# A graph layer's second product in one level of Strassen's seven-product form, with the sums of relu blocks on GpSimd

**Trace summary.** The page is one execution under the profiler, slowest core; times in us unless marked ns, Lnnn a source line. Parts: engine busy times, 40 slices in busy tenths (PEclk is TensorE's granted clock), DMA queues, the critical chain, the costliest instruction groups (busy, mean ns, idle before and its releaser), DMA issues.

```text
span 2124.0 us, 27637 instructions
## 1 busy us (share of the span) xinstructions
PE 2015.5 (95%) x10965; PEld 1117.2 (53%) x10967; DVE 955.9 (45%) x1152; ACT 537.8 (25%) x738; POOL 671.6 (32%) x798
## 2 busy tenths in 40 slices
PE   6589999999999999999999999999999999999997
PEld 5244555755555555645454545454545555554644
DVE  5768565231313232329494949494942313222210
ACT  1441303041413222231313131414130313223130
POOL 1733222243333333332423232323232232223100
PEclk9999999899999999999999999999999999999999
DMA  2301010112030312110202021111122021110000
GB/s 102 137 30 61 8 52 8 37 45 93 33 110 15 102 41 76 65 47 30 77 29 77 33 74 37 70 37 70 37 75 80 7 87 36 51 58 29 22 8 30
DMA packets 27663, 112.57 MB, mean 53 GB/s; under 512 B 4342, under 2 KB 12082, under 8 KB 25954
## 3 DMA queue, kind: packets, MB, share of 16 engines
q0 software_dynamic: 14400, 70.05, 9.8%
q1 hardware_dynamic: 13214, 41.86, 5.3%
HBM read 65.81 MB, written 46.82 MB: 53 GB/s over the span
## 4 chain that ended last, share of the span: by engine, by line
PE 70%; DVE 22%; issue 4%; ACT 2%; POOL 2%; DMA 1%; DVEq 0%; ACTq 0%; POOLq 0%
PE ps L526 13%; PE ps L527 13%; PE ps L528 13%; PE ps L546 4%; PE ps L549 4%; PE ps L548 4%; PE ps L547 4%; PE ps L550 4%; PE ps L551 4%; DVE arena L1003 4%; DVE arena L997 2%; DVE arena L998 2%; DVE arena L988 2%; DVE arena L987 2%; PE pst L496 1%
## 5 line engine op out<-in xcount | busy, mean ns | idle before, releaser
L526 PE MATMUL ps<-xth,w1h 128*128 128x500 f16 x1440 | 546.3, 379 | 30.5 <-DVE al L862 30.5
L527 PE MATMUL ps<-xtl,w1h 128*128 128x500 f16 x1440 | 543.4, 377 | 0.0
L528 PE MATMUL ps<-xth,w1l 128*128 128x500 f16 x1440 | 542.6, 377 | 0.0
L653 ACT ACTIVATE ps<-ps,vcol 128x500 f32<-128x500 f32 x240 | 177.8, 741 | 1223.1 <-PE ps L528 1223.1
L862 DVE TENSOR_TENSOR al<-ps,ah 128x500 f16<-128x500 f32 x240 | 162.1, 678 | 625.5 <-ACT ah L656 625.4
L546 PE MATMUL ps<-w,ah 128*128 128x384 f16 x960 | 315.9, 329 | 2.7 <-DVE base L868 2.7
L548 PE MATMUL ps<-w,ah 128*128 128x384 f16 x960 | 315.8, 329 | 0.0
L547 PE MATMUL ps<-w,ah 128*128 128x384 f16 x960 | 315.8, 329 | 0.0
L549 PE MATMUL ps<-w,ah 128*128 128x384 f16 x960 | 315.7, 329 | 0.0
L550 PE MATMUL ps<-w,al 128*128 128x384 f16 x960 | 315.4, 329 | 0.0
L551 PE MATMUL ps<-w,al 128*128 128x384 f16 x960 | 314.7, 328 | 0.0
(11 more groups left out here) (204 smaller groups left out, 1821.3 us busy)
## 6 DMA issues: line engine op xcount, KB each, us to landing
agg_scratch<-arena SPq DMA_DIRECT2D x30, 250.0 KB, 2.1
arena<-agg_scratch SPq DMA_DIRECT2D x6, 1250.0 KB, 5.3
agg_scratch<-arena SPq DMA_DIRECT2D x6, 1250.0 KB, 4.4
arena<-agg_scratch SPq DMA_DIRECT2D x5, 1500.0 KB, 7.7
w<-L_gnn_W_dram SPq DMA_DIRECT2D x6, 768.0 KB, 8.2
arena<-L_gnn_W_dram SPq DMA_DIRECT2D x3, 1536.0 KB, 10.0
out_dram<-base,idx_s POOLq DMA_INDIRECT x80, 3.1
arena<-dst_dram SPq DMA_DIRECT2D x1, 1220.7 KB
```

Source lines behind the costliest of these rows:

```text
L526: pe.matmul(ps1[m % 2][:, 0:GW], w1h[:, k, col], xth[:, k, :], start=(k == 0), stop=False)
L527: pe.matmul(ps1[m % 2][:, 0:GW], w1h[:, k, col], xtl[:, k, :], start=False, stop=False)
L528: mm = pe.matmul(ps1[m % 2][:, 0:GW], w1l[:, k, col], xth[:, k, :], start=False, stop=(k == KC - 1))
L653: act.activation(ps1[m % 2][:, 0:GW], ps1[m % 2][:, 0:GW], ACT.Relu, scale=vcol[:, 13, m:m + 1], bias=vcol[:, 14, m:m + 1]).then_inc(act_d ...
```

**Starting point.**

| what | value |
|---|---|
| median of 3 runs (lowest, highest) | 2127.26 us (2126.12, 2129.47) |
| span of the profiled execution | 2124.0 us |
| TensorE busy, share of span | 2015.5 us, 95% |
| VectorE / ScalarE / GpSimd busy | 955.9 / 537.8 / 671.6 us |
| start to start of matmuls of the second product | 0.16 us (1599.96, 1600.12) |
| end of GpSimd's last gather issue of a group, and start of the next group's first relu | 1647.64 us and 1642.52 us |

**Computes.**

```python
h = jnp.maximum(_layernorm(x, axis=-1), 0.0)
msg = jax.nn.relu(h[src]) + EPS_MSG
alpha = segment_softmax(msg * t, dst, N)
agg = jax.ops.segment_sum(msg * alpha, dst, num_segments=N)
z = (agg + h) @ W1 + b1                      # 768 x 1536
z = (z - bn_mean) * jax.lax.rsqrt(bn_var + EPS_BN) * bn_gamma + bn_beta
z = jax.nn.relu(z) @ W2 + b2                 # 1536 x 768
return x + h + z
```

**Patch.** A group's 500 rows become two halves of 250 rows, each a 2 x 2 block problem: two tiles of 125 rows against two halves of the 1,536 hidden units, and W2 as 2 x 2 blocks of 768 x 384. Seven products of these blocks, of 6 x 3 matmuls each, replace eight; three of them have plain relu blocks as operands and four have sums of them. The first product goes by pairs of blocks i and i+6 and has four PSUM banks. ScalarE writes a pair's relu in float32 to one buffer `hid` in SBUF, copies the three plain operands to float16, GpSimd then makes the four sums in place, ScalarE copies their high part, VectorE subtracts for the low part, and then `hid` is free for the next pair. Outputs are added per product, 14 additions of 384 columns per group. W2's four sums are made in the first group in the same manner from a second read of W2. The edges' sorting is done by indirect DMAs, the edges go in ten pieces of 250 (groups 3 to 12), and the scans in ten pieces too (groups 4 to 13), in 21 stages per piece, ten of which stand in the first product. The rest is moved to make room.

```diff
+    SLOT = ((0, 0, 0, True), (1, 1, 1, True), (3, 6, 0, False), (6, 3, 2, True), (4, 4, 0, False), (5, 2, 2, False),
+            (2, 5, 0, False))
+    READ_OUT = (-7, -5, 1, -1, 3, 4, 5)
+    ADDED = ((0, 0), (0, 0), (0, 1), (1, 1), (1, 1), (0, 1), (1, 0))
...
+            def block_sums(g, i):
+                h, at = hid[:, :, :, :], 4 * (MH * g + i)
+                wait_turn(pool, opa_ready, MH * g + i + 1, pool_turn)
+                pool.tensor_tensor(h[:, 1, 1, :], h[:, 0, 1, :], h[:, 1, 1, :], ALU.add).then_inc(s_step, 1)
+                wait_turn(pool, s_step, at + 1, pool_turn)
+                pool.tensor_tensor(h[:, 0, 1, :], h[:, 0, 0, :], h[:, 0, 1, :], ALU.subtract).then_inc(s_step, 1)
+                wait_turn(pool, s_step, at + 2, pool_turn)
+                pool.tensor_tensor(h[:, 0, 0, :], h[:, 1, 1, :], h[:, 0, 0, :], ALU.subtract).then_inc(s_step, 1)
+                wait_turn(pool, s_step, at + 3, pool_turn)
+                pool.tensor_tensor(h[:, 1, 0, :], h[:, 1, 0, :], h[:, 0, 0, :], ALU.subtract).then_inc(s_step, 1)
...
+            def rows_next(q):
+                for i in range(MH):
+                    block_sums(q - 1, i)
+                    if i < T:
+                        norm_tile(q, i, mv, ln, mv_ready, ln_step, T)
+                residual(q, 0)
+                residual(q, 1)
...
             def rows_move(g, more):
                 for t in range(T):
-                    wait_turn(pool, fin_ready, T * g + t + 1, pool_turn)
+                    wait_turn(pool, fin_step, 2 * SLOTS * g + SLOTS * (t // 2) + 6 + t % 2, pool_turn)
...
+                for i in range(MH):
+                    for half in range(2):
+                        m, j = i + MH * half, 2 * i + half
+                        o = (ps1[0], ps1[1], pq, pc)[j % 4]
+                        wait(pe, relu_done, MC * g + j - 3)
...
+            def second_product(g, slot):
+                q, s = slot // SLOTS, slot % SLOTS
+                rows, weights, bank, begins = SLOT[s]
+                o = (pa[q], pq, pc)[bank]
+                wait(pe, fin_step, 2 * SLOTS * g + SLOTS * q + READ_OUT[s])
+                for m in range(MH):
+                    if slot == 0:
+                        wait(pe, opa_ready, MH * g + m + 1)
...
+                    if slot == 2:
+                        wait(pe, op_ready, MH * g + m + 1)
+                    rows_h, rows_l = (ops_all[:, at:at + P] for at in (((7 * i + rows) * MH + m) * PW + R * q for i in range(2)))
+                    pe.matmul(o[:, 0:HALF], rows_h, w2c[:, 0, weights, m, :], start=(begins and m == 0), stop=False, skip_group_check=True)
+                    pe.matmul(o[:, 0:HALF], rows_h, w2c[:, 1, weights, m, :], start=False, stop=False, skip_group_check=True)
+                    mm = pe.matmul(o[:, 0:HALF], rows_l, w2c[:, 0, weights, m, :], start=False, stop=(m == MH - 1), skip_group_check=True)
+                mm.then_inc(mm2_done, 1)
...
+            def hidden(g, i):
+                for half in range(2):
+                    m = i + MH * half
+                    wait(act, mm1_done, MC * g + 2 * i + half + 1)
+                    wait(act, op_ready, MH * g + i)
+                    act.activation(hid[:, half, :, :].rearrange("p r (q n) -> p r q n", q=2),
+                                   (ps1[0], ps1[1], pq, pc)[(2 * i + half) % 4][:, 0:GW].rearrange("p (q r n) -> p r q n", q=2, r=2), ACT.Relu,
+                                   scale=vcol[:, 13, m:m + 1], bias=vcol[:, 14, m:m + 1]).then_inc(relu_done, 1)
+                wait(act, relu_done, MC * g + 2 * i + 2)
+                act.activation(ops[:, 0, 0:2, i, 0:PW], hid[:, :, 0, :], ACT.Copy).then_inc(opa_high, 1)
+                act.activation(ops[:, 0, 2, i, 0:PW], hid[:, 1, 1, :], ACT.Copy).then_inc(opa_high, 1)
+            def sums_high(g, i):
+                wait(act, s_step, 4 * (MH * g + i + 1))
+                act.activation(ops[:, 0, 3:7, i, 0:PW], hid[:, :, :, :].rearrange("p h r n -> p (h r) n"),
+                               ACT.Copy).then_inc(ops_high, 1)
...
+            def block_low(g, i):
+                h = hid[:, :, :, :]
+                wait(dve, opa_high, 2 * (MH * g + i) + 1)
+                dve.tensor_tensor(ops[:, 1, 0:2, i, 0:PW], h[:, :, 0, :], ops[:, 0, 0:2, i, 0:PW], ALU.subtract)
+                wait(dve, opa_high, 2 * (MH * g + i) + 2)
+                dve.tensor_tensor(ops[:, 1, 2, i, 0:PW], h[:, 1, 1, :], ops[:, 0, 2, i, 0:PW], ALU.subtract).then_inc(opa_ready, 1)
+            def sums_low(g, i):
+                wait(dve, ops_high, MH * g + i + 1)
+                dve.tensor_tensor(ops[:, 1, 3:7, i, 0:PW], hid[:, :, :, :].rearrange("p h r n -> p (h r) n"),
+                                  ops[:, 0, 3:7, i, 0:PW], ALU.subtract).then_inc(op_ready, 1)
+            def finish(g, slot):
...
+                cols = base[:, 2 * q + t, HALF * half:HALF * (half + 1)]
+                dve.scalar_tensor_tensor(cols, (pa[q], pq, pc)[SLOT[s][2]][:, 0:HALF], scol[:, 3:4], cols, ALU.mult, ALU.add).then_inc(fin_step, 1)
...
             def group(g, tail=False, nxt=True, edges=None, scans=None, sort=None):
+                for i in range(MH):
+                    block_low(g, i)
...
+                    sums_low(g, i)
+                    if scans is not None:
+                        for at in ((0, 1), (2, 3), (4, 5), (6, 7), (8,), (9,))[i]:
+                            scan_stage(scans, at)
+                    if nxt and i < T:
+                        statistics(g + 1, i, xin, bnraw, mv, rows_in, bn_raw, mv_ready, T)
...
+                for slot in range(2 * SLOTS):
+                    if nxt and slot in JOB_SLOT:
+                        x_low(g + 1, JOB_SLOT.index(slot), tail)
+                    if scans is not None and slot < 11:
+                        scan_stage(scans, slot + 10)
...
+                    finish(g, slot)
```

More of the change, by code:

```diff
@@ L143, in gnn_layer @@
[L143 to L154, removed]
+        s1row_cols = s1row.rearrange("p (h n) -> p h n", h=2)
@@ L157, in gnn_layer, with pb @@
+        row_c = ebuf[:, 2000:2500].rearrange("p (c n) -> p c n", c=2)
+        row_ac = ebuf[:, 1500:2500]
+        row_b = ebuf[:, 2500:3002].rearrange("p (c n) -> p c n", c=2)
+        def pb(name):
+            return ctx.enter_context(nc.psum_tensor(name, [P, 512], f32))
+        ps1 = [pb(f"ps1_{i}") for i in range(2)]
+        pst = [pb(f"pst_{i}") for i in range(2)]
+        pa = [pb(f"pa_{i}") for i in range(2)]
+        pq, pc = pb("pq"), pb("pc")
         in_edges, in_dstrow, in_vecs, in_b2, in_t = map(sem, ("in_edges", "in_dstrow", "in_vecs", "in_b2", "in_t"))
@@ L158, in gnn_layer @@
         in_w1 = [sem(f"in_w1_{c}") for c in range(KC)]
-        in_w2 = [sem(f"in_w2_{q}") for q in range(3)]
+        in_w2, in_w2part = sem("in_w2"), [sem(f"in_w2part_{i}") for i in range(2)]
         const_done = sem("const_done")
@@ L257, in _ @@
[L257 to L269, removed]
+                sp.dma_start(w2all[:, 4 * q:4 * q + 4, :],
+                             W2[512 * q:512 * (q + 1), :].rearrange("(m p) n -> p m n", p=P)).then_inc(in_w2, 16)
@@ new lines, in _ @@
+            sp.wait_ge(perm_ready, 1)
+            for i in range(MH):
+                wait(sp, w2_ready, i - 1)
+                for s in range(2):
+                    sp.dma_start(ebuf[:, 2 * D * (i % 2) + D * s:2 * D * (i % 2) + D * (s + 1)],
+                                 W2[P * (i + MH * s):P * (i + MH * s + 1), :]).then_inc(in_w2part[i % 2], 16)
+            sp.wait_ge(w2_ready, MH)
+            for i in range(5):
+                wait(sp, row_taken, i)
+                sp.dma_start(dst_row, dst[GW * i:GW * (i + 1)].partition_broadcast(R)).then_inc(in_dstrow, 16)
@@ new lines, in _, with agg_put @@
+            sp.wait_ge(cut_ready, 1)
+            sp.dma_start(cut_dram[0:E].rearrange("(a b) -> b a", b=R), place[0:R, 3, :]).then_inc(cut_put, 16)
+            sp.wait_ge(cut_put, 32)
+            def agg_put(e):
+                wait(sp, agg_ready, THIRDS * e)
+                sp.dma_start(cutp[:, :], cut_dram[bass.ds(PW * e, PW + 1)].partition_broadcast(P)).then_inc(cut_in, 16)
+                for i in range(THIRDS):
+                    wait(sp, agg_ready, THIRDS * e + i + 1)
+                    sp.dma_start(agg_dram[2 * i:2 * i + 2, :, bass.ds(PW * e, PW)].rearrange("c p e -> p c e"),
+                                 msg[:, 2 * i:2 * i + 2, :]).then_inc(agg_out, 16)
@@ new lines, in _, with agg_get @@
+            agg_put(0)
+            with sp.Fori(1, NE) as e:
+                agg_put(e)
+            sp.wait_ge(agg_out, 16 * THIRDS * NE)
+            def agg_get(q):
+                for p in range(2):
+                    wait(sp, xl_ready, KC * q + KH * p)
+                    sp.dma_start(msg, agg_dram[:, :, bass.ds(GW * (q - TAIL) + PW * p, PW)].rearrange("c p e -> p c e")).then_inc(agg_back, 16)
+            agg_get(TAIL)
+            with sp.Fori(TAIL + 1, NG) as q:
+                agg_get(q)
```

(218 more changed lines are left out.)

884 lines of the change are left out of this document (377 added, 507 removed).

**Effect.** The edit cost 23.5% of the run time.

The changed kernel takes 2628.36 us (2625.14 to 2631.29) against 2127.42 us (the median now of four executions of each), a ratio of 1.235 with the 95% interval 1.2331 to 1.237: 501 us slower.

The account below looks back on a forecast made before the run. TensorE set the time before; a serial chain through one relu buffer was to outlast its pace. 9 x 6 + 10 x 21 + 20 less 42 gave +242 us, taken a little lower: 2350 us, range 2170 to 2470.

Parts of the forecast that it names:

- a round of 9.3 us against 7.6: First product, per pair: the chain through one relu buffer takes about 9.3 us, while TensorE offers a pair every 7.6.
- the last pair ready 66 us into a plain group: Group without scans: last operands ready some 66 us in, while TensorE is done with the first product at 46.
- TensorE idle for 12 us: Second product, group without scans: TensorE can fill only two of seven products before the last pair, about 12 us idle.
- the 5.9 us of saved matmuls: Second product, each of 20 groups: 252 matmuls instead of 288, 36 x 0.164 = 5.9 us less.
- 6 us net: Each group without scans: about 12 us of TensorE idle time leaves a loss of 6 us net.
- 15 for VectorE's scans: Ten scan groups: scans between rounds hold the next subtraction and GpSimd's row norms, some 15 us more each.
- 21 us above a plain group of before: Ten scan groups: net loss of 21 us each, counted as 10 x 21 in the sum.
- the old scan groups' idle time: Scan groups of the kernel before: TensorE some 7% idle there; 42 us taken off the loss.
- the forecast's sum of 242: Whole kernel: 9 x 6 + 10 x 21 + 20, less 42, gives +242 us.
- the products' saving was to be 118 us: Second products of 20 groups: fewer matmuls take 118 us off if TensorE stayed full.
- 20 us were allowed for W2's sums: First group: making the weight sums adds 20 us.
- The strongest rival forecast: First product: GpSimd's sums overlap, round within 7.6 us, most of 118 us kept, near 2,010 us; faster 0.14.

**Why the time rose, and why the prediction was right in direction and short in size.**

**The words.** A group is 500 rows. Its first product makes six pairs of relu blocks; a pair becomes three plain operands and four sums for the seven products that follow. A round is the time from one pair's second relu to the next pair's. Groups 4 to 13 also run the segment softmax on VectorE (scan groups); groups 14 to 18 do not (tail groups).

**The main cause.** The relu of a pair, its copy, its subtraction, the four sums on GpSimd, the copy of the sums and their subtraction go one behind another through one single buffer, so the engines that prepare the operands do not overlap from pair to pair. A round takes 8.9 us in a tail group and 12.3 to 13.2 us where scan stages stand in it, TensorE offers a pair every 7.6 us, and TensorE's idle time grows from 108.5 to 626.7 us. With a second buffer and an order that starts the next pair before the sums of the last are awaited, with the same engines and nearly the same amount of work, the kernel took 2276.8 us: 352 of the 501 us came back. Buffer and order were changed together, and what each alone gives was not tried. The run leaves out b2 for room; the addition in its place has the same size but was 0.33 us faster, 26 us of GpSimd's time in all. With the sums on VectorE instead of GpSimd, and one buffer, the kernel took 2368.5 us. So the engine matters, but less than the series; the two gains overlap, and both changes together were not tried.

**Right: the direction, the round and the idle time of a tail group.** The forecast was 2,350 us (2,170 to 2,470), from a round of 9.3 us against 7.6; its terms as listed add up to 9.1, and the round is 8.92 us. It put the last pair ready 66 us into a plain group and TensorE idle for 12 us: in the tail group that starts at 2211.2 us the last subtraction ends at 2277.7, 66.5 us in, and TensorE is idle for 13.8 us. Less the 5.9 us of saved matmuls, plain groups were to lose 6 us net each; groups 14 to 18 lost (516.2 - 480.1) / 5 = 7.2, groups 1 to 3 only 1.0. The Trainium skill ("GPSIMD Engine Reference", section "Engine selection") advises VectorE for elementwise work, with two-input operations about twice as slow on GpSimd. The traces agree in direction: 0.63 to 0.71 us against 0.42 for a sum of 250 elements, a factor of 1.5 to 1.7.

**Wrong: the size of the scan groups, the term that failed.** The forecast took the 6 us net of a plain group, added 15 for VectorE's scans, and so put scan groups at 21 us above a plain group of before, near 116 to 118 us. They average 139.3. Less the old scan groups' idle time the ten were to lose 168 us and lost 374; these 206 us are most of the 259 by which the loss exceeds the forecast's sum of 242. The 15 us for the scans were near: with the scans cut to a tenth of their columns the scan groups fell by (1393.3 - 1231.2) / 10 = 16.2 us each. The step that failed is the 6 us, worked out for a plain group and taken over for the scan groups. With the four sums moved to VectorE the scan groups fell by (1393.3 - 1196.9) / 10 = 19.6 us each and the tail groups by 6.2: GpSimd's part costs three times as much in a scan group, and about half of that lies in the first round (19.9 us, then 9.8, in group 8). With the sums on VectorE and the scans narrow a scan group takes 102.4 us. The traces show three things behind this.

First, GpSimd is late by more than a tail group shows. In the changed kernel it must normalise the edge rows before it moves the finished rows, so the four moves, some 8 us each, begin only about 11 us before the second product ends (1314.0 and 1324.9 in group 8), though the addition that the first move needs had ended at 1297.7. In a tail group they begin 22 us before that end (2295.4 and 2317.1). The first sums of group 8 start 21 us after TensorE began the group (1209.5 - 1188.1), those of a tail group 12 to 16. From the trace after, GpSimd's last row move before group 8 and its first sum, then the last edge row's norm in that group and the first row move behind it:

```profile
1205.81 1.80 POOL L372 TENSOR_TENSOR base<-xin,b2row 128x768 f32<-128x768 f32 x1 [2.98 <-DMA out_dram<-base,idx_s]
1208.45 1.04 POOL L351 DMA_INDIRECT xin<-x_dram,idx_g  x1 [0.84 <-POOL base L372]
1209.52 0.72 POOL L412 TENSOR_TENSOR hid<-hid 128x250 f32<-128x250 f32 x1
...
1313.15 0.23 POOL L364 TENSOR_SCALAR ln_e<-ln_e 128x1 f32<-128x1 f32 x1 [0.20 <-POOL ln_e L362]
1314.04 1.12 POOL L399 DMA_INDIRECT out_dram<-base,idx_s  x1 [0.66 <-DVE base L1005]
```

Second, VectorE's scan stages lengthen the rounds after the first to 13.2, 13.1, 12.3 and 12.3 us in group 8; the sums of four of the six pairs start there some 1.3 us after their operands are ready, behind the norms of the next rows, whose statistics VectorE delivers after its scan stages. The stages also stand between the splits and the additions of the second product: TensorE waited 3.72 us there for the split of the next rows and 1.56 for an addition. With narrow scans the waits of these two kinds fell by 10.8 and 9.3 us over the whole run, within the 16.2 us per group. TensorE also waited 2.94 us for the edge rows behind GpSimd's norms.

Third, behind most of its waits TensorE runs at half speed for some microseconds (last section), which the forecast put at nothing. A scan group has 103.5 us of TensorE busy time in the changed kernel, and 93.7 us with the same matmuls when the sums are on VectorE and the scans narrow. Over the whole kernel the products' saving was to be 118 us and 17 show in the busy time; with the sums on VectorE and the scans narrow, where TensorE idles least (292.4 us), it is 2015.5 - 1899.4 = 116.

**Wrong: the first group.** 20 us were allowed for W2's sums; the group takes 193.7 us against 110.5. The trace shows TensorE waiting there 18.9 us for the second pair's relu, whose buffer waits for GpSimd's sums behind its first b2 additions and row gathers, then 26.1 us for the next rows' norms on GpSimd and ScalarE and 26.3 us in three pieces for W2's operands. Another 15.1 us go to an output addition, which stands in VectorE's order behind reads of the edges' destinations that VectorE awaits. No run took this apart, so what each of them costs is not shown; 180 to 194 us stay in every run.

**Left out.** In group 4, GpSimd issues 20 one-column gathers of 1.27 us each, with 0.30 between them, ahead of the first sums, and TensorE waits 29.6 us; the group takes 162 us, the scan groups behind it 130 to 140. The forecast did not count them.

**The strongest rival forecast** was that the round would stay within 7.6 us and leave some 2,010 us. With two buffers it does in tail groups, and they then take 96 us against 95.0 before. So even there the 5.9 us saved per group are not seen: TensorE waits 5.0 us in one piece after the first product, for VectorE's split of the next rows, and the matmuls behind it at first start 0.32 us apart instead of 0.16.

**What to carry to other kernels.**

Work saved on the engine that sets the time is lost if a new operand has to be made in series between two of its steps and the series takes longer than that engine's pace: add up the round through all engines, from buffer to buffer, and compare it with the pace of the engine that consumes it, in the group where the helpers are busiest and not in the quiet one. If the round is longer, give it a second buffer and let each engine's order start the next piece before it waits for the last one; only then ask which engine should do the sums.

**What the runs showed of the hardware that was not expected.**

TensorE at half speed behind a stall. In the changed kernel's scan group the matmuls behind an idle time of 4.93 us start 0.40 to 0.42 us apart and, 4.5 us later, 0.21 apart:

```profile
1215.96 0.60 PE L641 MATMUL pq<-xth,w1h 128*128 128x500 f16 x1 [4.93 <-ACT hid L736]
1216.36 0.62 PE L642 MATMUL pq<-xtl,w1h 128*128 128x500 f16 x1
...
1220.72 0.37 PE L641 MATMUL pq<-xth,w1h 128*128 128x500 f16 x1
1220.93 0.37 PE L642 MATMUL pq<-xtl,w1h 128*128 128x500 f16 x1
```

The granted clock of the windows falls with it, 0.64 from 1212 to 1218 us and 0.52 from 1242 to 1248, towards the lower of its two levels (1.2 of 2.4 GHz), and is 1.00 from 1224 to 1236. Not every wait is followed by this: behind one of 3.19 us, at 1229.14 us, the clock stays at 1.00. The Trainium skill ("TensorE: Matmul & The Clock Gate", Part 1) describes a clock that is halved after idling and released by activity; this trace agrees, with a spacing that is twice as long. About eleven matmuls at 0.2 us more each are some 2 us for this stall, an estimate from these rows.

GpSimd and VectorE slow each other. With two buffers they work on the pairs at the same time, and in the timeline of that run a sum takes 1.36 instead of 0.63 us, and the subtraction of 1,000 elements beside it 1.62 instead of 1.20 (in that run the 67 such subtractions that GpSimd's additions and subtractions overlap by more than half took 1.64 us in the median, the other 53 took 1.20):

```profile
2006.97 0.63 POOL L412 TENSOR_TENSOR hid<-hid 128x250 f32<-128x250 f32 x1 [0.18 <-POOL hid L410]
2007.03 1.62 DVE L991 TENSOR_TENSOR ops_all<-hid,ops_all 128x1000 f16<-128x1000 f32 x1 [1.14 <-ACT ops_all L742]
2007.77 1.36 POOL L414 TENSOR_TENSOR hid<-hid 128x250 f32<-128x250 f32 x1 [0.18 <-POOL hid L412]
```

The Trainium skill ("GPSIMD Engine Reference", section "Key points") says that GpSimd shares its SBUF interfaces with VectorE, with contention for VectorE instructions that have two SBUF inputs; the subtraction has two, and the trace agrees. In the changed kernel's series the two hardly meet in a tail group (five of its six such subtractions took 1.20 us), so it does not explain the loss there.
